# Layer 0's output projection in two halves, and the last expert's work placed between a sweep's gate and its result

## The chip, the cores and the metric

One Trainium2 chip, eight cores. Each core runs the same program on its own sequence of 512 tokens (the batch is 8), with no exchange between cores. A core has TensorE (PE, matmuls; PEld is its weight load), VectorE (DVE), ScalarE (ACT), GpSimd (POOL) and SyncE (SP), which issues the DMAs. The engines run on their own and meet at semaphores: each waits until a counter has reached a number. The metric is the device time of the slowest core in microseconds, lower is better.

## The reference

Four layers; each computes `x = x + s * g` from a layer norm `xn` of x, with s from a sequence mixer and g the SiLU of a feed-forward. Only the end of layer 0 matters here. Its mixer is a recurrent state-space layer whose output y is fed back into the next step, and its feed-forward picks one of eight experts for each token:

```python
def step(carry, inp):
    state, y_prev = carry
    xBC = silu(xBC_t + y_prev @ W_rxbc.T)
    ...
    g = y * silu(z_t)
    ms = jnp.mean(gg * gg, axis=-1, keepdims=True)
    yn = (gg * jax.lax.rsqrt(ms + EPS)).reshape(B, D_SSM) * norm_w
    out_t = yn @ W_out.T
...
gated = a * y + (1.0 - a) * x[None, :, :]
out = jnp.einsum('te,etd->td', onehot, gated)      # the experts, summed over e
...
x = x + s * _silu(ffn)
xn = _layernorm(x, axis=-1)                        # input of layer 1
```

Here s is [tokens, 128], y is [tokens, 256], everything in float32.

## The kernel before, in words

Activations lie transposed: 128 features on the partitions, the core's 512 tokens along the free dimension; y has two such planes (h = 0, 1). The recurrence is not run token by token. All 512 tokens are computed at once from a guess of y, seven times over: two sweeps in bfloat16, five in float32, each feeding its y back into the next. The last sweep (LAST = 6) gives the result, and its difference from the one before is kept to decide whether more are wanted; on this input none are.

One `stage` holds all seven sweeps (`recurrence`). In it each engine has its own written-out order, and nothing is scheduled by a planner. Work is cut along the tokens into HALVES, columns 0 to 255 and 256 to 511. At the end of a sweep, for each half q:

- VectorE `gated(q)` (L1044) multiplies g by silu(z), ScalarE squares it (L914), TensorE sums the squares over the features (`mean_square(q)`, L785), and ScalarE turns that into the scale rs (L917, L919).
- VectorE `fed_back(q)` multiplies g by rs (L1055, which raises `y_done`) and takes the difference to the last y (L1062, into t1).

The experts' matmuls fill TensorE's gaps in the sweeps: `fill(k, place)` issues units in the places named in FILL, and the last four units of all, expert 7's down projection (L661, into bank 7), stand in the last sweep ahead of `mean_square(0)`. VectorE's `weigh(e)` (L943) multiplies an expert's result by its coefficient into a temporary, and POOL's `add_expert(e)` (L828) sums these into `gff`. For expert 7, `weigh` comes after the last sweep, and VectorE adds it itself in two halves (L1093).

After the last sweep:

- TensorE waits for both halves of y (`y_done` 2), then runs the output projection L804: two matmuls of 512 columns, one for each plane, accumulated in bank 0. It raises `out_mm`.
- VectorE weighs expert 7, adds it (L1093, raises `gated`), waits for `out_mm`, and for each half waits for `gate_done` and multiplies projection and gate (L1098); then it adds x0 to each half (L1101, raises `x_out`), finds the largest difference (L1103) and later finishes the norm (L78).
- ScalarE loads the table for SiLU (L925), applies SiLU to the gate in halves (L928, raises `gate_done`), loads the table for logarithm and exponential (L929), and does its part of the norm (L67, L70, L72). Last it copies the differences to Yb (L934).
- TensorE does the norm's two pairs of matmuls (L57, L60) as `x_out` allows; POOL adds the differences to Y (L822) when L934 has written them.
- All engines meet at the stage's barrier, the flag is read, and layer 1's stage starts with its own loads and the matmul L1216.

A matmul in float32 shows as two records for each instruction, so two matmuls are "x4" in the rows.

Of the kernel before, what the change touches and what calls it, by code (L numbers as in the profile page):

```python
# [8 lines left out]
ALU = mybir.AluOpType  # L9
# [36 lines left out]
HALVES = [slice(h * TOK // 2, (h + 1) * TOK // 2) for h in range(2)]  # L46
HALF = TOK // 2
# [33 lines left out]
NE = 8  # L81
# [121 lines left out]
def setup_stage(nc, mem, A, x0, m, start, w, f, memory, bias_dram, signal, w_in, w_dt, raw, conv_w, conv_b, vec, w_out, w_raw, wdt_raw):  # L203
# [9 lines left out]
    GROUPS_OF_BLOCKS = 2 * INNER  # L213
    NORM_BANKS = (0, 1, 2, 3)
    IN_BANK = (0, 1, 2, 0, 1, 2)
# [5 lines left out]
    with stage(nc, *NORM, "x_loaded", "centre_loaded", "ident_loaded", "down_loaded", "swap_loaded", "up_loaded", "rows_loaded", "in_loaded", "mixer_loaded", "set",  # L221
# [98 lines left out]
        def _(pe):  # L320
# [15 lines left out]
            pe.wait_ge(s["x_loaded"], 16)  # L336
            norm_on_tensor(pe, s, mem, x0, NORM_BANKS, 0)
            pe.wait_ge(s["up_loaded"], 16)
# [44 lines left out]
        def _(act):  # L383
# [10 lines left out]
            act.wait_ge(s["set"], 2)  # L394
            norm_on_scalar(act, s, mem, NORM_BANKS)
            act.wait_ge(s["down_loaded"], 32)
# [42 lines left out]
        def _(dve):  # L439
# [18 lines left out]
            across(dve, s, "across", 1, down_coef, NST - 2, 1 << (NST - 2 - INNER), tmp, down, P)  # L458
            norm_on_vector(dve, s, mem, xn, NORM_BANKS)
            move(dve, 0)  # L460
# [103 lines left out]
def newly_weighable(k):  # L564
    return weighable(k)[len(weighable(k - 1)) if k else 0:]
# [8 lines left out]
MIXED = ("rest", "mid", "xe_done", "up_mm", "h_done", "down_mm", "weighted", "summed")  # L574
ENDING = ("diff", "worst_done", "worst_mm", "out_mm", "gated", "gate_done", "scaled", "flag_done", *NORM)
NORM_BANKS = (2, 3, 4, 5)


def recurrence(nc, mem, sweeps, out, w=None, loaded=None, routed=None, later=()):
# [5 lines left out]
    ps = mem["ps"]  # L585
    LAST = len(sweeps) - 1
# [42 lines left out]
    with stage(nc, *PER_SWEEP, *(MIXED if w else ()), *(ENDING if out else ())) as (block, s):  # L629
        def need(engine, name, k, i):  # L630
            engine.wait_ge(s[name], count(name, k, i))
# [11 lines left out]
        def _(pe):  # L643
# [155 lines left out]
                sweep(k, m)  # L799
            if True:  # L800
                g = sweeps[LAST]["g"]
                need(pe, "y_done", LAST, 2)
                for h in range(2):
                    last = pe.matmul(ps[0][:, :], out["w_out"][:, h, :], g[:, h, :], start=(h == 0), stop=(h == 1))  # L804
                last.then_inc(s["out_mm"], 1)
                norm_on_tensor(pe, s, mem, out["x1"], NORM_BANKS, 1)
                pe.wait_ge(s["worst_done"], 1)
                pe.transpose(ps[1][0:1, 0:P], out["worst"][:, :], mem["ident"][:, :]).then_inc(s["worst_mm"], 1)
# [128 lines left out]
        def _(dve):  # L937
            def weigh(e):
                dve.wait_ge(s["down_mm"], e + 1)
                dve.wait_ge(routed["spread"], 16)  # L940
                if e >= 2:
                    dve.wait_ge(s["summed"], e - 1)
                dve.scalar_tensor_tensor(w["tmp"][e % 2], ps[UP_BANKS[e % 2]][:, :], w["b2"][:, e:e + 1], w["cbc"][:, e, :],  # L943
                                         ALU.add, ALU.mult).then_inc(s["weighted"], 1)

            def sweep(k, m):
# [3 lines left out]
                Gm, decay, GM, lda_upto, dtx, dtxe, S, E, g, rs = (m[n] for n in ("Gm", "decay", "GM", "lda_upto", "dtx", "dtxe", "S", "E", "g", "rs"))  # L950
# [90 lines left out]
                def gated(q):  # L1041
                    cols = HALVES[q]
                    need(dve, "t_add", k, q + 1)
                    dve.tensor_tensor(g[:, :, cols], g[:, :, cols], zs[:, :, cols], ALU.mult).then_inc(s["g_done"], 1)  # L1044

                def fed_back(q):
                    cols = HALVES[q]
                    after = slice(1 + cols.start, 1 + cols.stop)
                    scale = rs[:, cols][:, None, :].to_broadcast([P, 2, HALF])
                    need(dve, "rs_done", k, q + 1)  # L1050
                    need(dve, "g_done", k, q + 1)
                    if low:
                        dve.tensor_tensor(m["Yb"][:, :, after], g[:, :, cols], scale, ALU.mult).then_inc(s["fed_back"], 1)
                    else:
                        dve.tensor_tensor(g[:, :, cols], g[:, :, cols], scale, ALU.mult).then_inc(s["y_done"], 1)  # L1055
                        need(dve, "y_done", k, q + 1)
                        need(dve, "y_kept", k, 0)
                        if k < LAST:
                            dve.tensor_tensor(m["Yb"][:, :, after], g[:, :, cols], m["Y"][:, :, cols], ALU.subtract).then_inc(s["fed_back"], 1)  # L1059
                        else:  # L1060
                            need(dve, "ms_mm", k, q + 1)
                            dve.tensor_tensor(m["t1"][:, :, cols], g[:, :, cols], m["Y"][:, :, cols], ALU.subtract).then_inc(s["diff"], 1)  # L1062
# [13 lines left out]
                with_skip(1)  # L1076
                past_added(1)
                gated(1)
                fed_back(0)
                fed_back(1)  # L1080

# [2 lines left out]
            if True:  # L1084
                m = sweeps[LAST]
                t1, rs = m["t1"], m["rs"]
                if w is not None:
                    for e in newly_weighable(LAST + 1):
                        weigh(e)
                    dve.wait_ge(s["summed"], NE - 1)  # L1090
                    dve.wait_ge(s["weighted"], NE)
                    for cols in HALVES:
                        dve.tensor_tensor(out["gate"][:, cols], out["gate"][:, cols], w["tmp"][(NE - 1) % 2][:, cols], ALU.add).then_inc(s["gated"], 1)  # L1093
                dve.wait_ge(s["out_mm"], 1)
                for h, cols in enumerate(HALVES):
                    if w is not None:
                        dve.wait_ge(s["gate_done"], h + 1)
                    dve.tensor_tensor(out["scaled"][:, cols], ps[0][:, cols], out["gate"][:, cols], ALU.mult).then_inc(s["scaled"], 1)  # L1098
                for h, cols in enumerate(HALVES):
                    dve.wait_ge(s["scaled"], h + 1)  # L1100
                    dve.tensor_tensor(out["x1"][:, cols], out["scaled"][:, cols], out["x0"][:, cols], ALU.add).then_inc(s["x_out"], 1)  # L1101
                dve.wait_ge(s["diff"], 2)
                dve.tensor_reduce(out["worst"][:, :], t1[:, :, :].rearrange("p j t -> p (j t)"), AX.X, ALU.max,  # L1103
                                  apply_absolute_value=True).then_inc(s["worst_done"], 1)
                norm_on_vector(dve, s, mem, out["xn"], NORM_BANKS)
                dve.wait_ge(s["worst_mm"], 1)
                dve.tensor_reduce(rs[0:1, 0:1], ps[1][0:1, 0:P], AX.X, ALU.max).then_inc(s["worst_done"], 1)
                dve.wait_ge(s["worst_done"], 2)

                dve.tensor_scalar(rs[0:1, 0:1], rs[0:1, 0:1], SETTLED, None, ALU.is_le).then_inc(s["worst_done"], 1)  # L1110
                dve.wait_ge(s["worst_done"], 3)
                dve.tensor_copy(out["flag"][:, :], rs[0:1, 0:1]).then_inc(s["flag_done"], 1)
                dve.wait_ge(s["flag_done"], 1)
# [1228 lines left out]
```

## Time and profile before

| | us |
|---|---|
| median of 3 runs | 514.39 |
| the three runs | 512.69, 514.39, 542.93 |
| the profiled execution | 513.35 |
| its span on the slowest core (core 4) | 511.4 |
| spans of the eight cores | 505.2 to 511.4 |
| TensorE busy (share of the span) | 427.9 (84%) |
| VectorE busy | 345.2 (68%) |
| ScalarE busy | 295.1 (58%) |
| POOL busy | 188.7 (37%) |

The span is the time from the first to the last instruction of a core; the execution's own time is a little more, since it has what lies around that. Busy time is a mean over all stages. The end of layer 0 lies at about 256 to 275 us of core 4's span, at slightly other times on the other cores. A timeline row reads: start, duration of the whole group of instructions, engine, line, operation, output and input, count, and in brackets how long the engine was idle before it and what ended the idle time. Instructions in one group overlap a little, so a group of two is shorter than twice one. The granted TensorE clock is given as a share of 2.4 GHz: 1.00 is 2.4 GHz, 0.50 is 1.2 GHz.

### The profile page before, as it was taken

What the parts mean: (1) busy time and instruction counts of PE and PEld (TensorE: products, weight loads), DVE (VectorE), ACT (ScalarE), POOL (GpSimd) and SP (SyncE); (2) the same over time, 40 slices, a digit from 0 to 9 for tenths busy, and PEclk for the clock granted to TensorE, in tenths of its full rate; (3) what the DMA queues carried; (4) which work ended last, traced back from release to release, by engine and by line L of the source; (5) the groups of instructions that cost most, each with busy time, mean ns of one, the idle gap of its engine ahead of it and who ended that gap; (6) DMA issues with size and microseconds to landing.
All of it is one profiled execution on the core that took longest, in us unless ns stands there. A gap on an engine that the chain in (4) does not pass through costs nothing. (4 is left out here: it accounts for less than half of the span.)

```text
span 511.4 us, 8611 instructions; the slowest of 8 cores (505.2 to 511.4 us)
## 1 busy us (share of the span) xinstructions
PE 427.9 (84%) x2874; PEld 266.6 (52%) x2874; DVE 345.2 (68%) x920; ACT 295.1 (58%) x681; POOL 188.7 (37%) x211
## 2 busy tenths in 40 slices
PE   3768757879999898998965687799999968899994
PEld 2545633436666566665732345444666343577772
DVE  3594659585656778696965645467888144999994
ACT  4251873545526262626344255648999265899993
POOL 3213188212106061423306600170850013899950
PEclk9586857999999999999966879898999988999997
DMA  7942000830000000000003673166310003600000
GB/s 196 269 154 106 5 1 1 275 110 0 1 1 0 3 0 1 0 2 1 1 0 67 223 196 139 38 156 136 66 24 2 1 10 97 140 1 4 1 3 21
DMA packets 15025, 31.39 MB, mean 61 GB/s; under 512 B 4884, under 2 KB 9316, under 8 KB 14180
## 3 DMA queue, kind: packets, MB, share of 16 engines
q1 hardware_dynamic: 14980, 30.82, 21.8%
q8 instruction: 25, 0.41, 0.4%
q14 instruction: 20, 0.16, 0.1%
HBM read 28.84 MB, written 1.97 MB: 60 GB/s over the span
## 5 line engine op out<-in xcount | busy, mean ns | idle before, releaser
L1655 ACT ACTIVATE l_sc<-l_sc,l_nmax 128x512 f32<-128x512 f32 (+3 forms) x128 | 81.0, 636 | 6.2 <-DVE l_nmax L1720 5.9
L1720 DVE CUSTOM_DVE_ANT_0 l_sc<-bank,l_gb 128x512 f32<-128x512 f32 (+3 forms) x128 | 71.8, 585 | 7.4 <-PE bank L1597 6.7
L1604 PE MATMUL bank<-ident,l_sc 128*128 128x128 f32 x416 | 69.9, 282 | 5.1 <-ACT l_sc L1655 3.9
L1604 PEld LDWEIGHTS bank<-ident,l_sc 128*128 128x128 f32 x416 | 48.6, 142 | 25.9 <-ACT l_sc L1655 22.0
L1688 POOL TENSOR_TENSOR l_gb<-l_position_bias,l_gate 128x512 f32<-128x512 f32 x56 | 58.0, 1061 | 7.9 <-DVE l_nmax L1720 7.8
L834 POOL TENSOR_TENSOR l_lda_upto<-l_upto,l_lda 128x512 f32<-128x512 f32 x20 | 20.2, 1040 | 102.5 <-DVE l_lda L979 102.5
L1597 PE MATMUL bank<-k_stack,q_stack 96*128 96x512 bf16 (+3 forms) x128 | 43.2, 348 | 0.3 <-DMA k_stack<-l_parts_dram_k 0.3
L1584 DVE COPY l_PT<-bank 128x512 f32<-128x512 f32 (+3 forms) x64 | 37.7, 588 | 3.5 <-PE bank L1604 3.0
L653 PE MATMUL bank<-l_xe,l_position_bias 128*128 128x512 f32 x64 | 33.4, 655 | 0.0
L1582 ACT ACTIVATE l_PT<-bank 128x512 f32<-128x512 f32 (+3 forms) x64 | 32.0, 500 | 0.0
L1614 PE MATMUL bank<-l_PT,l_vm 128*32 128x128 f32 x832 | 29.6, 278 | 1.8 <-DVE l_PT L1584 1.8
L1498 POOL MEMSET l_vm<- 128x2048 f32 x2 | 3.6, 1809 | 71.8 <-POOLq L43 71.8
L661 PE MATMUL bank<-l_position_bias 128*128 128x512 f32 x64 | 30.1, 593 | 0.0
L236 POOL TENSOR_TENSOR l_GM<-l_act,l_coef 128x128 f32<-128x128 f32 x28 | 12.0, 449 | 38.3 <-PE bank L247 30.3
L914 ACT ACTIVATE l_t<-l_g 128x512 f32<-128x512 f32 (+1 forms) x14 | 8.7, 622 | 29.3 <-DVE l_g L1044 29.3
L688 PE MATMUL bank<-l_Yb,l_w_r 128*128 128x256 bf16 x208 | 24.7, 273 | 0.0
L1655 ACT ACTIVATION_READ_ACCUMULATOR l_sc<-l_sc,l_nmax 128x1 f32 x128 | 24.7, 193 | 0.0
L1614 PEld LDWEIGHTS bank<-l_PT,l_vm 128*32 128x32 f32 x832 | 20.9, 110 | 7.2 <-ACT l_PT L1582 4.0
L1023 DVE TENSOR_TENSOR l_GM<-l_decay,l_Gm 128x512 f32<-128x512 f32 (+1 forms) x28 | 23.5, 838 | 0.0
L1677 POOL TENSOR_TENSOR l_gb<-w_rel,w_slope 128x512 f32<-128x512 f32 x16 | 16.2, 1040 | 15.4 <-DVE l_nmax L1720 15.3
L688 PEld LDWEIGHTS bank<-l_Yb,l_w_r 128*128 128x128 bf16 x208 | 19.6, 98 | 3.1 <-DVE l_Yb L1059 0.8
L247 PE MATMUL bank<-l_g,l_GM 128*128 128x129 f32 x56 | 11.7, 354 | 9.3 <-ACT l_GM L234 3.8
(389 smaller groups left out, 959.3 us busy)
## 6 DMA issues: line engine op xcount, KB each, us to landing
l_position_bias<-l_bias_rows_dram SPq DMA_DIRECT2D x16, 448.0 KB, 6.6
l_position_bias<-in_w SPq DMA_DIRECT2D x2, 2048.0 KB
l_xe<-moe_pick SPq DMA_DIRECT2D x1, 2048.0 KB, 8.9
l_position_bias<-moe_coef SPq DMA_DIRECT2D x1, 2048.0 KB, 9.7
l_share<-l_share_dram SPq DMA_DIRECT2D x4, 512.0 KB, 6.2
q_stack<-l_parts_dram_q SPq DMA_DIRECT2D x2, 864.0 KB
k_stack<-l_parts_dram_k SPq DMA_DIRECT2D x6, 288.0 KB
l_parts_dram_q<-l_parts SPq DMA_DIRECT2D x6, 128.0 KB, 1.7
```

The lines of the kernel that those rows point to most:

```text
L653: pe.matmul(bank[:, :], w["w1"][:, e, f * P:(f + 1) * P], w["xe"][:, e, :], start=(e == 0), stop=False)
L661: last = pe.matmul(ps[UP_BANKS[e % 2]][:, :], w["w2"][:, e, f, :], w["h"][:, f, :], start=(f == 0), stop=(f == FT - 1))
L688: last = pe.matmul(ps[n][:, HALVES[q]], w_r[:, part, h, p * P:(p + 1) * P], Yb[:, h, HALVES[q]], start=(h == 0 and part == 0), stop=(h == ...
L1023: dve.tensor_tensor(GM[:, c, :, :], decay[:, c, :, :], Gm[:, c, :][:, None, :].to_broadcast([P, NHM, P]), ALU.mult).then_inc(s["GM_done"], 1)
L1582: engine.activation(dst, src, ACT.Copy).then_inc(s["act_copied"], 1)
L1584: engine.tensor_copy(dst, src).then_inc(s[copier(n) + "_copied"], 1)
L1597: pe.matmul(ps[SCORE_BANKS[n % NBUF]][:, 0:k], stacks[0][:, g, c, i * P:(i + 1) * P], stacks[1][:, g, c, 0:k], start=True, stop=True).then ...
L1604: last = pe.transpose(ps[TURN_BANKS[n % NTURN]][:, j * P:(j + 1) * P], sc[:, n % RING_TILES, j * P:(j + 1) * P], mem["ident"][:, :])
L1614: last = pe.matmul(ps[OUT_BANK][cols, i * P:(i + 1) * P], vm[:, g, j, cols], PT[:, m % 2, c, j, :], start=False, stop=(g == GROUPS - 1 and ...
L1655: act.activation(sc[:, n % RING_TILES, 0:k], sc[:, n % RING_TILES, 0:k], ACT.Exp, scale=-1.0, bias=nmax[:, n:n + 1], accum_out=rsum[:, i, ...
L1688: pool.tensor_tensor(t["gb"][:, n % n_gate, :], bias(h, i), gate[:, i, h:h + 1].to_broadcast([P, NT]), ALU.mult).then_inc(s["pool_gated"], 1)
L1720: dve.tensor_tensor_reduce(sc[:, n % RING_TILES, 0:k], mem["ps"][SCORE_BANKS[n % NBUF]][:, 0:k], b, 1.0, 3e38, ALU.add, ALU.min, nmax[:, n ...
```

## The change

The output projection is split along the tokens. TensorE waits for the first half of y, runs two matmuls of 256 columns into bank 6, then waits for the second half and runs two more into bank 7; each pair raises `out_mm`. VectorE's block for the last expert (`weigh`, the two waits, the two additions L1093) moves from behind the last sweep to between `gated(1)` and `fed_back(0)` of the last sweep. The products L1098 then wait for their own half of the projection.

```diff
+OUT_BANKS = (6, 7)
...
                 g = sweeps[LAST]["g"]
-                need(pe, "y_done", LAST, 2)
-                for h in range(2):
-                    last = pe.matmul(ps[0][:, :], out["w_out"][:, h, :], g[:, h, :], start=(h == 0), stop=(h == 1))
-                last.then_inc(s["out_mm"], 1)
+                for q, cols in enumerate(HALVES):
+                    need(pe, "y_done", LAST, q + 1)
+                    for h in range(2):
+                        last = pe.matmul(ps[OUT_BANKS[q]][:, 0:HALF], out["w_out"][:, h, :], g[:, h, cols], start=(h == 0), stop=(h == 1))
+                    last.then_inc(s["out_mm"], 1)
...
                 gated(1)
-                fed_back(0)
-                fed_back(1)
-
-            for k, m in enumerate(sweeps):
-                sweep(k, m)
-            if True:
-                m = sweeps[LAST]
-                t1, rs = m["t1"], m["rs"]
-                if w is not None:
+                if k == LAST and w is not None:
                     for e in newly_weighable(LAST + 1):
                         weigh(e)
                     dve.wait_ge(s["summed"], NE - 1)
                     dve.wait_ge(s["weighted"], NE)
                     for cols in HALVES:
                         dve.tensor_tensor(out["gate"][:, cols], out["gate"][:, cols], w["tmp"][(NE - 1) % 2][:, cols], ALU.add).then_inc(s["gated"], 1)
-                dve.wait_ge(s["out_mm"], 1)
+                fed_back(0)
+                fed_back(1)
+
+            for k, m in enumerate(sweeps):
+                sweep(k, m)
+            if True:
+                m = sweeps[LAST]
+                t1, rs = m["t1"], m["rs"]
                 for h, cols in enumerate(HALVES):
+                    dve.wait_ge(s["out_mm"], h + 1)
                     if w is not None:
                         dve.wait_ge(s["gate_done"], h + 1)
-                    dve.tensor_tensor(out["scaled"][:, cols], ps[0][:, cols], out["gate"][:, cols], ALU.mult).then_inc(s["scaled"], 1)
+                    dve.tensor_tensor(out["scaled"][:, cols], ps[OUT_BANKS[h]][:, 0:HALF], out["gate"][:, cols], ALU.mult).then_inc(s["scaled"], 1)
```

## Rows read from the trace of the kernel before

**Rows 1.** The page: busy times, and the shares of the chain by engine.
```profile
PE 427.9 (84%) x2874; PEld 266.6 (52%) x2874; DVE 345.2 (68%) x920; ACT 295.1 (58%) x681; POOL 188.7 (37%) x211
...
ACT 11%; PE 2%; DMA 2%; issue 1%; DVE 1%; SPq 0%; DVEq 0%
```

**Rows 2.** The list of cores: span and mean granted TensorE clock.
```profile
core 3: 510.2 us, clock 0.917
core 4: 511.4 us, clock 0.904
```

**Rows 3.** Timeline of core 4, TensorE: start, duration, work, idle before.
```profile
258.19 1.13 PE L785 MATMUL bank<-l_t,ones 128*128 128x256 f32 x4 [1.53 <-ACT l_t L914]
261.06 3.78 PE L804 MATMUL bank<-l_g,l_w_out 128*128 128x512 f32 x4 [1.74 <-DVE l_g L1055]
266.02 2.07 PE L57 MATMUL bank<-x,centre 128*128 128x256 f32 x4 [1.18 <-DVE x L1101]
...
275.54 2.08 PE L1216 MATMUL bank<-xa,w_cn_w 128*128 128x256 f32 x4 [5.53 <-issue]
```

**Rows 4.** Timeline of core 4, VectorE.
```profile
256.33 0.69 DVE L1044 TENSOR_TENSOR l_g<-l_g,l_zs 128x512 f32<-128x512 f32 x1
...
260.31 0.69 DVE L1055 TENSOR_TENSOR l_g<-l_g,l_rs 128x512 f32<-128x512 f32 x1 [1.24 <-ACT l_rs L919]
261.04 0.69 DVE L1062 TENSOR_TENSOR l_t<-l_g,l_Y 128x512 f32<-128x512 f32 x1
261.65 0.74 DVE L943 SCALAR_TENSOR_TENSOR ln_rs<-bank,l_b,l_position_bias 128x512 f32<-128x512 f32 x1
262.50 0.76 DVE L1093 TENSOR_TENSOR l_gff<-l_gff,ln_rs 128x256 f32<-128x256 f32 x2
264.88 0.76 DVE L1098 TENSOR_TENSOR ln_sq<-bank,l_gff 128x256 f32<-128x256 f32 x2 [1.62 <-PE bank L804]
265.55 0.75 DVE L1101 TENSOR_TENSOR x<-ln_sq,l_x 128x256 f32<-128x256 f32 x2
```

**Rows 5.** Timeline of core 4, ScalarE.
```profile
260.30 1.28 ACT L925 ACT_TABLE_LOAD   x1
262.95 0.75 ACT L928 ACTIVATE l_gff<-l_gff 128x256 f32<-128x256 f32 x2 [1.37 <-DVE l_gff L1093]
...
267.28 0.38 ACT L67 ACTIVATE ln_xc<-bank 128x256 f32<-128x256 f32 x1 [2.27 <-PE bank L57]
...
270.67 1.13 ACT L934 ACTIVATE l_Yb<-l_t 128x512 bf16<-128x512 f32 x2
```

**Rows 6.** Timeline of core 4, earlier in the last sweep, all engines.
```profile
241.51 1.28 ACT L887 ACT_TABLE_LOAD   x1
...
242.80 0.23 ACT L889 ACTIVATE l_small<-l_small 128x32 f32<-128x32 f32 x1
...
246.79 1.27 POOL L828 TENSOR_TENSOR l_gff<-l_gff,ln_sq 128x512 f32<-128x512 f32 x1
...
254.77 1.02 PE L661 MATMUL bank<-l_position_bias 128*128 128x512 f32 x2
```

**Rows 7.** Windows of core 4: length, busy by engine, granted clock, DMA, GB/s.
```profile
261.00:262.00 1.00, 0.94 (x1) 0.50 (x2) 0.97 (x3) 0.58 (x1) 0.00 (x0) 0.50 0.00 0
```

**Rows 8.** Timeline of core 0, the same stretch.
```profile
256.50 0.69 DVE L1055 TENSOR_TENSOR l_g<-l_g,l_rs 128x512 f32<-128x512 f32 x1 [1.24 <-ACT l_rs L919]
...
259.14 0.75 ACT L928 ACTIVATE l_gff<-l_gff 128x256 f32<-128x256 f32 x2 [1.37 <-DVE l_gff L1093]
259.66 0.76 DVE L1098 TENSOR_TENSOR ln_sq<-bank,l_gff 128x256 f32<-128x256 f32 x2 [0.22 <-ACT l_gff L928]
...
260.80 1.13 PE L57 MATMUL bank<-x,centre 128*128 128x256 f32 x4 [1.57 <-DVE x L1101]
...
264.76 1.13 ACT L934 ACTIVATE l_Yb<-l_t 128x512 bf16<-128x512 f32 x2
```

**Rows 9.** Line L804 of core 3: duration in ns min/median/max, first and last start.
```profile
L804 PE MATMUL bank<-l_g,l_w_out x4: 592/592/697, 256.8 to 258.2; 128*128 128x512 f32 x4
```

More of the change, by code:

```diff
@@ L1078, in sweep @@
                 gated(1)
+                if k == LAST and w is not None:
+                    for e in newly_weighable(LAST + 1):
+                        weigh(e)
+                    dve.wait_ge(s["summed"], NE - 1)
+                    dve.wait_ge(s["weighted"], NE)
+                    for cols in HALVES:
+                        dve.tensor_tensor(out["gate"][:, cols], out["gate"][:, cols], w["tmp"][(NE - 1) % 2][:, cols], ALU.add).then_inc(s["gated"], 1)
                 fed_back(0)
@@ L1086, in _ @@
                 t1, rs = m["t1"], m["rs"]
-                if w is not None:
[L1088 to L1093, printed above, removed]
-                dve.wait_ge(s["out_mm"], 1)
                 for h, cols in enumerate(HALVES):
+                    dve.wait_ge(s["out_mm"], h + 1)
                     if w is not None:
                         dve.wait_ge(s["gate_done"], h + 1)
-                    dve.tensor_tensor(out["scaled"][:, cols], ps[0][:, cols], out["gate"][:, cols], ALU.mult).then_inc(s["scaled"], 1)
+                    dve.tensor_tensor(out["scaled"][:, cols], ps[OUT_BANKS[h]][:, 0:HALF], out["gate"][:, cols], ALU.mult).then_inc(s["scaled"], 1)
                 for h, cols in enumerate(HALVES):
```

## The prediction

> **What bounds the kernel now.** I read the busy shares first: TensorE is busy 84% of the span, but that is an average over four layers, and the page's chain of waits, followed back from the last instruction, adds up to only 17% of the span [rows 1]. Neither says what sets the end of layer 0. So I went to the list of cores (core 4 sets the span with 511.4 us, core 3 has 510.2 [rows 2]) and then, on core 4, to the timeline of each engine from 256 to 276 us. There one chain can be followed by eye, since each start is the end of one other piece of work plus a few hundredths.
>
> Call T0 the start of the second half of L1055 (multiply g by its scale), 260.31 us on core 4 [rows 4]. TensorE starts the projection at 261.06, T0 + 0.75, after 1.74 us in which it waited for exactly that result, and streams for 3.78 us [rows 3]. VectorE takes the product up at 264.88 (L1098), with 1.62 us idle before it [rows 4]. Two L1098 and the first L1101 later TensorE starts the norm at 266.02, T0 + 5.71 [rows 3]. From there ScalarE follows (L67, then the two L934 at 270.67 [rows 5]), POOL adds what L934 wrote, the stage's barrier falls, and the first matmul of layer 1 starts at 275.54 [rows 3]. Nothing in that tail waits for anything but the link before it, so what is taken off ahead of 266.02 comes off the start of layer 1.
>
> The last expert's work lies beside this: L943 at 261.65 and L1093 at 262.50 run on VectorE while TensorE streams [rows 4]. But ScalarE had its table for the gate at 261.58 and stood idle 1.37 us for L1093 [rows 5]. That hardly hurts where the product comes at 264.88; it would as soon as the product is early.
>
> **The change part by part.**
>
> 1. The expert block (one L943, two L1093) moves to behind the second L1044, which starts at 256.33. By the present starts, L1062 to L943 is 0.61 us, L943 to L1093 is 0.85, and two halves of 256 columns take 0.67 from start to start of the next work (L1098 at 264.88, L1101 at 265.55) [rows 4]. So the first L1055 starts at 256.33 + 0.61 + 0.85 + 0.67 = 258.46. Before, it started as soon as ScalarE had its scale; now it is late for that, but it isn't on the chain. Its L1062 follows 0.73 later (260.31 to 261.04) and ends by 259.88. The second L1055 is not held: its scale comes at 260.31 whatever VectorE does, which leaves 0.43 us of cover. Beyond that the block would cost one for one.
>
> 2. The waits that move with the block: the last expert's matmuls (L661, the last two start at 254.77 and take 1.02, so 255.79) and POOL's last sum (L828, ends 248.06) [rows 6]. Both lie over 1 us ahead of 256.94, where L943 would start, so they cost nothing. Behind them on VectorE stand L1055 and L1062 of the first half, and for these wait TensorE's first half and nothing else that is due before 259.3.
>
> 3. The first half of the projection, two matmuls of 256 columns into bank 6. The same shape is L785: four records in 1.13 us at the high clock, ending 259.32 [rows 3]. Its operand is ready at 258.46 + 0.75 = 259.21, TensorE is free at 259.3: it starts there, T0 - 1.0, in what is now an idle gap.
>
> 4. The second half, after T0 + 0.75. At the high clock it costs 1.13. At the low one the nearest row is L57, four records of 256 columns in 2.07 [rows 3]. In this execution core 4 had 0.50 of full speed from 261 to 262 us, that is 1.2 GHz, after two gaps of 1.5 and 1.74 us with 1.13 us of work between them [rows 3, 7]. I take the low clock for core 4, as there, so the second product is at VectorE at T0 + 0.75 + 2.07 + 0.04 = T0 + 2.86 (0.04 is the step from 264.84 to 264.88). Should the clock be low from the first half on, eight records of 256 columns are the 3.78 us of L804, from T0 - 1.0: T0 + 2.8, the same.
>
> 5. The gate. L1093 is now done before the table load L925 ends at 261.58, so L928 starts at 261.60, T0 + 1.29, not 262.95 [rows 5]. On core 0, where the gate came last, L1098 started 0.52 after L928 (259.14 to 259.66) [rows 8]. So the first L1098 can start at T0 + 1.81 and the second at about T0 + 2.15: the gate is early enough at the low clock, and is itself the bound at the high one. That a table is usable at once shows elsewhere in this trace: L887 ends at 242.79 and L889 starts at 242.80 [rows 6]. The Trainium skill speaks against this (ScalarE: Activation LUTs, What ACT_TABLE_LOAD costs): about 1283 ns of load, which the trace confirms with 1.28, and some 1380 ns of drain for each switch, which these two rows don't show. By that page L928 would start 1.38 later, and the sum would be 1.2 us smaller.
>
> 6. New order at the end, low clock: second L1098 at T0 + 2.86. From the second L1098 to L57 is now 266.02 - 264.88 - 0.34 = 0.80 [rows 3, 4]. L57 starts at T0 + 3.66 in place of T0 + 5.71: **2.05 us less**. High clock: second L1098 at T0 + 2.15, L57 at T0 + 2.95, in place of core 0's 260.80 - 256.50 = 4.30 [rows 8]: **1.35 us less**.
>
> 7. The other table load, L929, which takes ScalarE back to the norm's functions, starts behind L928, at about 261.60 + 0.75 = 262.35, and takes 1.28 like L925, to 263.65. L67 needs it and comes 1.26 after L57 (266.02 to 267.28 [rows 3, 5]), so at 265.23: hidden. At the high clock L67 comes 0.73 behind L57, at T0 + 3.68 against T0 + 3.34, still hidden by 0.34.
>
> 8. More instructions: four matmuls for two, with as many weight loads. Columns in all are the same, and the starts and loads lie within the rows of L785 and L57 that I used. New banks 6 and 7 are free: the last expert's L943 reads bank 7 ahead of both results on the same engine. No DMA is moved.
>
> Sum: core 4 goes from 511.4 to 509.35 and core 3, whose projection ran at the high clock (0.59 us a record [rows 9] against 3.78 / 4 on core 4), so 1.35, from 510.2 to 508.85. The slowest core is still core 4. The profiled execution took 513.35 us, 1.95 more than its span; less 2.05 that is **511.3 us**. The median of the three runs shown is 514.39, and the two undisturbed ones among them, 512.69 and 514.39, lie about the profiled one.
>
> **The rivals.**
>
> - The clock stays up on core 4. For: the idle 1.74 us ahead of L804 are largely filled. Then L57 starts at T0 + 2.95, 2.76 less, and the way from L57 to L934, 4.65 on core 4 (266.02 to 270.67), becomes 3.96 as on core 0 (260.80 to 264.76 [rows 8]), 0.69 less. But core 3 then sets the span with 508.85: 510.8 us. Against: the activity ahead of the fall changes by only a few tenths of a microsecond. The Trainium skill (TensorE: Matmul & The Clock Gate, Why this matters for your kernels) asks for no long idle gaps between bursts, which favours this rival; the trace agrees so far that core 4 had lost the high clock right behind its gaps [rows 7]. Chance 0.22.
> - The gain is lost to the clock later; this one ends on the other side. Core 4 takes 10.36 from T0 to L934 (270.67), core 0 takes 8.26 (264.76) [rows 5, 8]: a low spell over this stretch costs 2.1 us. If moving the work brings core 4, or a core close behind it, one more such spell in a stage bound by TensorE, the time is 513.4; with two it is 515.5 (511.3 + 2.1, + 4.2). It decides from one spell on. For: cores 3 and 4 run one program and differ by 1.2 us [rows 2]. Against: nothing ties later spells to this edit. Chance 0.16.
> - The table isn't usable right behind its load. All that L928 itself shows is a start 1.37 after it [rows 5]; were that the table's own and not L1093's, L928 would stay at T0 + 2.64, the first L1098 at T0 + 3.16, the second at T0 + 3.50, L57 at T0 + 4.30: 1.41 less at the low clock and nothing at the high one, where core 3 keeps 510.2: 512.1 us. Rows 6 speak against it. The drain that the Trainium skill names (page and section of step 5) speaks for it. Chance 0.03.
> - The block on VectorE holds up the second L1055: the expert's operands late by more than 1.15 + 0.43 us. It would eat the gain from 2.05 us beyond that. Rows 6 have them on time. Chance 0.03, some 513.5 us.
> - The halves bring nothing, as something else sets the barrier. The rows show nothing else at work there. Chance 0.03, 513.35 us.
>
> **How the numbers follow.** The forecast has 0.53. The cases lie between 510.8 and 515.5; runs of one kernel lie 0.85 about their middle, by the two undisturbed ones. I leave out the second spell and the farthest tail below: 509.2 to 514.2. Two per cent (10 us), about what a measurement of this kernel can tell from no change, are five times the sum. Every case above is within 2%: same 0.96, faster 0.02, slower 0.02, these for clocks that fall otherwise as a whole.
>
> **What would show it.** In the changed trace, on a core with T0 taken at the second L1055: the expert's L943 right behind the second L1044, the first L1055 about 0.8 later than before, the second still within 0.05 of ScalarE's L919; first projection half starting at T0 - 1.0, L928 within 0.05 of the end of its table load; L57 at T0 + 3.66 (low) or T0 + 2.95 (high); layer 1's first matmul some 2.05 or 1.35 earlier against T0. The forecast is wrong if the second L1055 waits for VectorE, if L928 starts well after its table, or if the stages from layer 1 on take longer than before by more than a microsecond on the slowest core.

## The result and the profile after

The changed kernel takes 0.9947 of the time of the one before, with a 95% interval of 0.9925 to 0.9970, from 20 executions of each; on the 514.2 us of the kernel before that is 2.7 us less (1.5 to 3.9). It is faster by less than 2%. Some executions of either kernel run several per cent longer, with the cores of a die at a lower granted clock, and the ratio leaves them out. The profiled execution took 510.28 us with a span of 508.3; before it was 513.35 and 511.4. The other rows of the page hardly moved: TensorE is busy 424.9 us (84%), VectorE 345.0 (68%), ScalarE 295.2 (58%), and the chain that ended last has the shares of before.

The list of cores of the kernel after, to be read beside [rows 2]:

```profile
core 0: 508.3 us, clock 0.907
...
core 4: 503.7 us, clock 0.933
```

The slowest core is now core 0; the others end 4 to 8 us earlier. Its T0 is 260.52, about where core 4 had it before, so it is the one to compare with [rows 3 to 5]. The timeline of core 0 after, from the last gate to layer 1's first matmul, VectorE, ScalarE and TensorE together (L1044 of before is now L1046, L943 is L945, L1093 is L1087, L1055 is L1057, L804 is L806, L925 and L928 are L927 and L930, L1098 is L1100, L1216 is L1218):

```profile
256.55 0.69 DVE L1046 TENSOR_TENSOR l_g<-l_g,l_zs 128x512 f32<-128x512 f32 x1
...
257.16 0.74 DVE L945 SCALAR_TENSOR_TENSOR ln_rs<-bank,l_b,l_position_bias 128x512 f32<-128x512 f32 x1
...
258.01 0.76 DVE L1087 TENSOR_TENSOR l_gff<-l_gff,ln_rs 128x256 f32<-128x256 f32 x2
...
258.69 0.68 DVE L1057 TENSOR_TENSOR l_g<-l_g,l_rs 128x512 f32<-128x512 f32 x1
...
259.43 1.13 PE L806 MATMUL bank<-l_g,l_w_out 128*128 128x256 f32 x4
...
260.51 1.28 ACT L927 ACT_TABLE_LOAD   x1
260.52 0.69 DVE L1057 TENSOR_TENSOR l_g<-l_g,l_rs 128x512 f32<-128x512 f32 x1 [0.43 <-ACT l_rs L921]
...
261.27 1.13 PE L806 MATMUL bank<-l_g,l_w_out 128*128 128x256 f32 x4 [0.72 <-DVE l_g L1057]
261.81 0.72 ACT L930 ACTIVATE l_gff<-l_gff 128x256 f32<-128x256 f32 x2
262.32 0.76 DVE L1100 TENSOR_TENSOR ln_sq<-bank,l_gff 128x256 f32<-128x256 f32 x2 [0.38 <-ACT l_gff L930]
262.54 1.28 ACT L931 ACT_TABLE_LOAD   x1
...
263.47 1.85 PE L57 MATMUL bank<-x,centre 128*128 128x256 f32 x4 [1.06 <-DVE x L1103]
...
264.50 0.38 ACT L67 ACTIVATE ln_xc<-bank 128x256 f32<-128x256 f32 x1 [0.68 <-PE bank L57]
...
272.76 2.07 PE L1218 MATMUL bank<-xa,w_cn_w 128*128 128x256 f32 x4 [5.52 <-issue]
```

The norm starts at 263.47 - 260.52 = T0 + 2.95 and layer 1 at T0 + 12.24; core 4 of before had T0 + 5.71 and T0 + 15.23. Both halves of the projection take 1.13 us, the high clock's figure. All eight cores look alike in this: their norm starts at T0 + 2.94 or 2.95, and on seven of them the clock stays high through the norm too, so that layer 1 starts at T0 + 11.36 or 11.37.

That is not all of it. From layer 1's first matmul to the last instruction nothing was changed. Before, the eight cores took 235.86 to 241.04 us for it (span less the start of L1216); now they take 235.5 to 236.4. Windows from layer 1's first matmul on, with lengths of 3, 3, 4, 5, 5 us, on core 3 of the kernel before, the one that took longest (columns: length, busy by engine, granted clock, DMA share, GB/s):

```profile
269.16:272.16 3.00, 3.00 (x6) 1.83 (x6) 2.85 (x8) 1.85 (x3) 3.00 (x2) 0.53 0.60 156
272.16:275.16 3.00, 1.50 (x7) 0.58 (x6) 2.96 (x10) 1.16 (x3) 3.00 (x3) 1.00 1.04 271
275.16:279.16 4.00, 1.62 (x5) 1.25 (x6) 3.56 (x9) 0.00 (x0) 4.00 (x3) 0.53 0.58 149
279.16:284.16 5.00, 5.00 (x10) 1.13 (x8) 0.22 (x1) 1.18 (x3) 4.26 (x3) 0.50 0.93 282
284.16:289.16 5.00, 4.67 (x15) 3.44 (x14) 2.14 (x4) 1.03 (x3) 0.00 (x0) 0.50 0.54 141
```

and the same windows of core 4 after, which stands for all eight:

```profile
267.86:270.86 3.00, 3.00 (x6) 1.85 (x6) 2.85 (x8) 1.85 (x3) 3.00 (x2) 0.50 0.62 131
270.86:273.86 3.00, 2.27 (x7) 0.82 (x6) 2.96 (x10) 1.16 (x3) 3.00 (x3) 0.75 0.98 299
273.86:277.86 4.00, 1.63 (x5) 1.25 (x6) 3.55 (x9) 0.00 (x0) 4.00 (x3) 0.74 0.46 160
277.86:282.86 5.00, 5.00 (x21) 2.33 (x20) 1.78 (x4) 1.41 (x4) 4.26 (x3) 0.87 0.98 315
282.86:287.86 5.00, 3.58 (x13) 2.29 (x12) 2.72 (x9) 1.85 (x4) 0.00 (x0) 0.81 0.55 114
```

In the first 10 us VectorE is the busy engine (2.85 and 2.96 of 3 us), and it does the same work in both whatever TensorE's clock. From 10 to 15 us TensorE is busy all the time; there core 3 of before had 0.50 of full speed and got 10 matmul records through, core 4 after had 0.87 and got 21.

Where the time goes shows at the norm that ends layer 1 (L57 again). TensorE's rows for it, on core 3 and core 4 of before and then on core 4 after:

```profile
316.64 2.07 PE L57 MATMUL bank<-x,centre 128*128 128x256 f32 x4 [2.70 <-DVE x L1412]
...
318.13 2.08 PE L57 MATMUL bank<-x,centre 128*128 128x256 f32 x4 [2.70 <-DVE x L1412]
...
310.35 2.08 PE L57 MATMUL bank<-x,centre 128*128 128x256 f32 x4 [2.76 <-DVE x L1414]
```

That is 47.48, 42.59 and 42.49 us behind layer 1's first matmul. Over the two kernels and all the experiments below, 104 cores in all, the window from 10 to 15 us behind layer 1's first matmul sorts the cores without overlap. In 45 of them the granted clock there is 0.80 to 0.89, and this norm comes after 42.4 to 43.0 us; in 59 it is 0.50, and the norm comes after 44.1 to 47.7. I call the first kind the good pattern. Layer 2 then takes 91.9 to 92.5 us on every core, and what is left 100.4 to 104.1 on cores of either kind, but for six cores of the last section. So the difference between the kinds arises in layer 1.

So two things changed: the way from T0 to layer 1, and when TensorE is at the low clock in layer 1. The experiments take them apart.

### The profile page after: what moved, and what is told of

The parts are those of the page before. It is cut to its first block and busy times, and to the rows that moved or that the text cites. A ratio compares the mean times of both kernels' runs of the same rounds, so it can differ in the third digit from the quotient of the medians.

```text
span 508.3 us, 8618 instructions; the slowest of 8 cores (500.2 to 508.3 us)
## 1 busy us (share of the span) xinstructions
PE 424.9 (84%) x2876; PEld 266.1 (52%) x2878; DVE 345.0 (68%) x920; ACT 295.2 (58%) x681; POOL 189.0 (37%) x211
## 5 line engine op out<-in xcount | busy, mean ns | idle before, releaser
L236 POOL TENSOR_TENSOR l_GM<-l_act,l_coef 128x128 f32<-128x128 f32 x28 | 12.2, 453 | 38.0 <-PE bank L247 29.9
L654 PEld LDWEIGHTS bank<-l_xe,l_position_bias 128*128 128x128 f32 x64 | 12.5, 211 | 13.2 <-issue 11.7
```

The lines of the kernel that those rows point to most:

```text
L654: pe.matmul(bank[:, :], w["w1"][:, e, f * P:(f + 1) * P], w["xe"][:, e, :], start=(e == 0), stop=False)
```

## The experiments

Columns of this table, worked out from each kernel's timelines: cores at the low clock in the projection, start of the norm and of layer 1 behind T0, and the time from layer 1's first matmul to the end. The last column compares with the kernel before, run on the same chip. Cores at 0.81 in the last layer (last section) are left out of the time to the end, and block_longer's T0 lies itself 0.38 later than ScalarE's scale.

| kernel | low cores | norm, T0 + | layer 1, T0 + | to the end | ratio, 95% interval |
|---|---|---|---|---|---|
| before, profiled twice | 8 of 16 | 4.30 or 5.71 | 12.73 to 15.24 | 235.6 to 241.8 | 1 |
| after, profiled three times | 0 of 24 | 2.93 to 2.95 | 11.35 to 12.39 | 235.2 to 236.5 | 0.9947, 0.9953, 0.9968 |
| split_only | 0 of 8 | 4.30, 4.31 | 12.90 to 13.83 | 236.8 to 241.8 | 1.0043 (1.0011 to 1.0075) |
| move_only | 2 of 8 | 3.90 or 5.71 | 12.32 to 15.25 | 235.8 to 241.4 | 1.0018 (0.9999 to 1.0037) |
| gap_filled | 0 of 8 | 4.30, 4.31 | 12.72 to 13.19 | 236.3 to 239.1 | 0.9997 (0.9982 to 1.0012) |
| block_longer | 6 of 8 | 2.72 or 3.7 to 3.9 | 11.14 to 12.33 | 235.5 to 239.3 | 0.9963 (0.9908 to 1.0018) |
| barrier_later | 0 of 8 | 2.93, 2.94 | 13.34 to 14.40 | 237.6 to 240.6 | none |
| tail_filled | 0 of 8 | 2.94 | 11.36 to 12.42 | 235.4 to 238.5 | 0.9967 (0.9917 to 1.0018) |
| keep_later | 0 of 8 | 2.94 | 9.80 to 10.85 | 236.9 to 240.6 | 0.9977 (0.9915 to 1.0038) |
| keep_later_filled | 0 of 8 | 2.93, 2.94 | 9.79 to 9.83 | 237.5 to 241.3 | 1.0033 (1.0021 to 1.0046) |

**The two parts alone.** split_only has the halves but leaves the expert's block where it was:

```diff
-OUT_BANKS = (6, 7)
+OUT_BANKS = (6, 0)
...
                 gated(1)
-                if k == LAST and w is not None:
...
                 t1, rs = m["t1"], m["rs"]
+                if w is not None:
+                    for e in newly_weighable(LAST + 1):
+                        weigh(e)
```

> The projection runs in two halves, but the last expert's block stays behind the last sweep (second half into bank 0, since the expert's product still waits in bank 7). T0 is the start of the second multiplication of g by its scale. Theory (gate and projection are two chains of which the later one sets the norm; the first half also fills TensorE's gap): the gate is as late as before, so the first product of L1098's kind starts at T0 + 3.16 and the norm at T0 + 4.30 on every core, never T0 + 5.71; the median falls by some 1.0 to 1.5 us against the kernel before, from the cores that had the low clock. Rival (the halves alone bring it all): the norm starts at T0 + 2.95 and the median falls by 2.7 us.

On all eight cores the norm starts at T0 + 4.30. Timeline of core 4 of split_only (T0 is 259.52):

```profile
260.27 1.13 PE L806 MATMUL bank<-l_g,l_w_out 128*128 128x256 f32 x4 [0.88 <-DVE l_g L1057]
...
262.16 0.75 ACT L930 ACTIVATE l_gff<-l_gff 128x256 f32<-128x256 f32 x2 [1.38 <-DVE l_gff L1095]
262.68 0.76 DVE L1100 TENSOR_TENSOR ln_sq<-bank,l_gff 128x256 f32<-128x256 f32 x2 [0.22 <-ACT l_gff L930]
...
263.83 2.08 PE L57 MATMUL bank<-x,centre 128*128 128x256 f32 x4 [2.43 <-DVE x L1103]
```

The projection is done at 261.40 and its product waits until 262.68 for the gate: the halves gain only what they give back to cores that had the low clock. But the whole is 2.2 us slower than before (0.0043 of 514), not 1 to 1.5 faster. That was a miss, and it isn't in this stage: the late cores 4 and 5 lost it behind layer 1's start, where they took 240.65 and 241.83 us to the end and core 4 of before took 235.86. All eight cores had 0.50 in the window from 10 to 15 us. (In this profile core 2 ended last, at 515.8, for the reason in the last section; core 5 ended at 515.5 without it.)

move_only has the block moved and the projection whole:

```diff
-                for q, cols in enumerate(HALVES):
-                    need(pe, "y_done", LAST, q + 1)
...
+                need(pe, "y_done", LAST, 2)
+                for h in range(2):
+                    last = pe.matmul(ps[0][:, :], out["w_out"][:, h, :], g[:, h, :], start=(h == 0), stop=(h == 1))
+                last.then_inc(s["out_mm"], 1)
```

> The last expert's block stands between gate and result, but the projection is one piece of 512 columns that waits for both halves. Theory: TensorE's gap is back, so on some of the eight cores the projection takes 3.78 us (low clock) and the norm starts at T0 + 5.71; on the others it takes 1.98 and the norm starts at T0 + 3.91. The median falls by 0 to 0.4 us. Rival (the move of the expert brings it all): the norm starts at T0 + 2.95 and the median falls by 2.7 us. Rival on the clock (which cores are low has nothing to do with the gap): as many low cores as in the changed kernel, that is none.

Timelines of move_only, core 4 (T0 260.29) and then core 0 (T0 256.54):

```profile
261.04 3.78 PE L805 MATMUL bank<-l_g,l_w_out 128*128 128x512 f32 x4 [1.74 <-DVE l_g L1056]
...
264.86 0.76 DVE L1099 TENSOR_TENSOR ln_sq<-bank,l_gff 128x256 f32<-128x256 f32 x2 [3.15 <-PE bank L805]
...
257.28 1.98 PE L805 MATMUL bank<-l_g,l_w_out 128*128 128x512 f32 x4 [1.74 <-DVE l_g L1056]
...
259.30 0.75 DVE L1099 TENSOR_TENSOR ln_sq<-bank,l_gff 128x256 f32<-128x256 f32 x2 [1.35 <-PE bank L805]
```

Now the product waits for the projection and the early gate is worth 0.40 us on a high core (T0 + 3.90 for 4.30) and nothing on a low one. Each part alone leaves the other chain in place; both together give 1.36 on a high core. The two chains meet in one instruction. The time, expected to fall by 0 to 0.4 us, came out 0.9 longer (between 0.1 less and 1.9 more), so no gain shows. The six high cores start layer 1 at T0 + 12.3, all of them without the good pattern, and took 238.1 to 241.4 us from there.

**The gap and the clock.** gap_filled is the kernel before with matmuls that nobody reads in TensorE's gap:

```diff
+                for n in range(3):
+                    pe.matmul(ps[6][:, 0:HALF], mem["ones_mean"][:, :], out["x0"][:, 0:HALF], start=True, stop=True)
                 need(pe, "y_done", LAST, 2)
```

> The kernel before, with three matmuls of 256 columns whose result nobody reads put ahead of the wait for both halves, so that TensorE has work in its gap of 1.74 us. Theory (the gap costs the high clock): the projection takes 1.98 us on all eight cores, the norm starts at T0 + 4.30 to 4.4, and layer 1's first matmul at about T0 + 12.2 to 13; the median falls by 1.0 to 1.5 us although work was added. Rival (the clock fell by chance): about half of the cores at 3.78 us as in the kernel before, and the median the same or up by 0.1.

Timeline of gap_filled, core 4:

```profile
262.86 1.46 PE L803 MATMUL bank<-l_x,ones_mean 128*128 128x256 f32 x6
...
264.76 1.99 PE L806 MATMUL bank<-l_g,l_w_out 128*128 128x512 f32 x4 [0.44 <-DVE l_g L1057]
```

The projection takes 1.98 or 1.99 on all eight cores, on four of them after T0 of over 260. Put together: where TensorE idles the 1.74 us (before, move_only), 10 of 24 cores had the low clock; where half the projection or useless work fills it (gap_filled, split_only, and all runs of the changed projection but block_longer), 0 of 72. The way to layer 1 got 2.5 us shorter on a core that would have been low (12.72 for 15.23), as expected. But the whole stayed where it was (0.9997), another miss at the same place: the late core 3 started layer 1 at 273.06, 2.5 before core 4 of before, and took 238.24 from there. Six of the eight cores lacked the good pattern.

block_longer takes away the cover of step 1:

```diff
                         dve.tensor_tensor(out["gate"][:, cols], out["gate"][:, cols], w["tmp"][(NE - 1) % 2][:, cols], ALU.add).then_inc(s["gated"], 1)
+                    dve.tensor_tensor(E[:, :, P:], E[:, :, P:], E[:, :, P:], ALU.max)
                 fed_back(0)
```

> The changed kernel with one more VectorE operation of 128x768 (a maximum of E with itself) behind the last expert's block, some 0.9 us. The cover of 0.43 us behind which the block was to lie is gone: the second multiplication by the scale starts some 0.45 us after ScalarE has the scale. Theory: the gate doesn't move (it hangs on the table load), so the first 0.23 us of that are still free: the norm starts 3.17 us after ScalarE's scale is ready, where it was 2.95. Rival (one for one from the first tenth on): 3.4.

Timeline of block_longer, core 0 (ScalarE's scale was ready at 254.69, so T0 is 0.38 late):

```profile
252.88 0.95 DVE L1088 TENSOR_TENSOR l_E<-l_E 128x768 f32<-128x768 f32 x1
253.74 0.69 DVE L1057 TENSOR_TENSOR l_g<-l_g,l_rs 128x512 f32<-128x512 f32 x1
254.46 0.69 DVE L1064 TENSOR_TENSOR l_t<-l_g,l_Y 128x512 f32<-128x512 f32 x1
...
254.49 3.50 PE L806 MATMUL bank<-l_g,l_w_out 128*128 128x256 f32 x8 [0.76 <-DVE l_g L1057]
...
255.07 0.68 DVE L1057 TENSOR_TENSOR l_g<-l_g,l_rs 128x512 f32<-128x512 f32 x1
...
258.83 1.13 PE L57 MATMUL bank<-x,centre 128*128 128x256 f32 x4 [0.85 <-DVE x L1104]
```

On the two cores that stayed high the norm starts 2.72 + 0.38 = 3.10 after the scale: of 0.38 us, 0.16 shows, since the gate hangs on the table load and doesn't move. That is near the theory's 3.17 and not the rival's 3.4. Not expected was the rest: the first half now comes 0.87 later, TensorE's gap is back with 0.76 us, and six of eight cores fell to the low clock, with the norm 4.1 to 4.3 us after the scale. So work that hides behind the cover from the second half still delays the first half, and with it TensorE; delays between 0 and 0.87 us were not tried. Here the low cores are not repaid in layer 1: the six lack the good pattern and took 238.6 to 239.3 us from layer 1 on, the two high ones have it and took 235.5 and 235.7.

**Where layer 1 starts.** barrier_later holds the stage's end for two POOL operations and changes nothing else:

```diff
                 keep(LAST, j)
+            for n in range(2):
+                pool.tensor_tensor(w["xe"][:, n, :] if w else sweeps[0]["E"][:, n, :], out["x0"][:, :], out["x0"][:, :], ALU.add)
```

> The changed kernel with two more additions of 128x512 on POOL behind its last work of the stage (their result is not read), 1.09 us each, so that the barrier and layer 1's start come 2.2 us later and nothing else in layer 0 moves. Theory (the moment at which layer 1 starts, against the steps in which TensorE's clock changes, decides how long layer 1 runs at the low clock): layer 1's first matmul at T0 + 13.5, and from there to the end not the 235.5 to 236.4 us of the changed kernel but 237 to 241 on most cores that came early; the mean over the cores rises by more than 2.2 us, by 3 to 5. Rival (the rest of the kernel does not care when it starts): 235.5 to 236.4 on all cores, and every time up by 2.2 us.

Layer 1 starts 1.98 us later against T0. Windows of barrier_later, core 2, from layer 1's start on:

```profile
267.94:270.94 3.00, 3.00 (x6) 1.85 (x6) 2.86 (x8) 1.84 (x3) 3.00 (x2) 0.50 0.64 164
270.94:273.94 3.00, 1.67 (x7) 0.58 (x6) 2.96 (x10) 1.16 (x3) 3.00 (x3) 0.97 1.02 375
273.94:277.94 4.00, 1.62 (x5) 1.25 (x6) 3.55 (x9) 0.00 (x0) 4.00 (x3) 0.57 0.32 72
277.94:282.94 5.00, 5.00 (x10) 1.13 (x8) 0.22 (x1) 1.18 (x3) 4.26 (x3) 0.50 0.96 298
```

This is the pattern of core 3 before: the clock is back early, in a stretch where VectorE is the bound, and gone when TensorE is busy. Core 6 has it too; on the others the clock comes back only from 6 to 10 us and is at 0.50 from 10 to 15 all the same. All six cores that were not otherwise disturbed took 237.6 to 240.6 us to the end; not one had the 235.2 to 236.5 of the changed kernel. From T0 to the end these six took 252.4 us on average, the eight cores after 247.4: the 2.0 us of delay cost 5.0, where 3 to 5 were expected. Its four executions (518.43 to 543.66) give no ratio, so this rests on the traces.

keep_later goes the other way. It takes the last copies on ScalarE and additions on POOL out of the stage; they stand ahead of each further sweep, which this input doesn't need:

```diff
             with nc.Fori(0, TOK - SWEEPS):
+                with stage(nc, "copied", "kept") as (block, s):
+                    @block.scalar
+                    def _(act):
+                        act.activation(m["Yb"][:, :, 1:], m["t1"][:, :, :], ACT.Copy).then_inc(s["copied"], 1)
...
-            for j in range(2):
-                keep(LAST, j)
```

> The changed kernel with the last copies to Yb on ScalarE and the last additions to Y on POOL taken out of the stage and put in front of each further sweep, which this input doesn't need. Theory: the barrier no longer waits for POOL (its end was 2.8 us behind the start of the copies) but for VectorE's flag, about 0.9 us earlier: layer 1's first matmul at T0 + 10.4 instead of T0 + 11.36. What the whole gains depends on the clock in layer 1: with 235.5 to 236.4 us from there to the end it is 0.9 us; if the earlier start changes the pattern of the clock, it can be a loss of 1 to 4. Rival: no effect at T0 + 11.36, as something else holds the barrier.

Layer 1 starts at T0 + 9.80, 1.56 us earlier than after; I had expected 0.9. No gain over the changed kernel shows (0.9977, 0.9915 to 1.0038, against 0.9947 to 0.9968): all eight cores took 236.9 to 240.6 to the end. Windows of keep_later, core 2, the first three from layer 1's start and the one at 10 us:

```profile
264.99:267.99 3.00, 3.00 (x6) 1.85 (x6) 2.85 (x8) 1.85 (x3) 3.00 (x2) 0.50 0.52 79
267.99:270.99 3.00, 2.90 (x7) 0.96 (x6) 2.96 (x10) 0.79 (x3) 3.00 (x3) 0.50 0.95 241
270.99:274.99 4.00, 1.61 (x6) 0.69 (x6) 3.74 (x9) 0.40 (x1) 4.00 (x3) 0.93 0.83 233
274.99:279.99 5.00, 5.00 (x12) 1.97 (x12) 0.69 (x1) 1.41 (x4) 4.26 (x3) 0.50 0.76 153
```

Seven cores look like this, and layer 1's norm comes 44.1 to 44.2 us behind its first matmul, 1.6 later than on most cores after: just what the earlier start had gained. Core 0 has the pattern of core 2 of barrier_later instead, and there the norm comes after 47.6 us.

tail_filled tries to keep the clock up at the start of layer 1, with idle work behind the norm:

```diff
                 pe.transpose(ps[1][0:1, 0:P], out["worst"][:, :], mem["ident"][:, :]).then_inc(s["worst_mm"], 1)
+                for n in range(6):
+                    pe.matmul(ps[0][:, 0:HALF], mem["ones_mean"][:, :], out["x0"][:, 0:HALF], start=True, stop=True)
```

> The changed kernel with six matmuls of 256 columns, whose result nobody reads, behind TensorE's last work of the stage, where it is idle for some 5 us up to layer 1. They take 3.4 us at the high clock, so they end before the barrier. Theory (the low clock at layer 1's start is due to this idle time): TensorE is at the high clock at layer 1's first matmuls (0.50 of full speed before), and from there to the end takes 1 to 2 us less than 235.5, unless the fall only comes later in layer 1. Rival: the clock is low at the start all the same, or the time stays the same to 0.5 us.

Timeline of tail_filled, core 4, and its windows from there on:

```profile
266.54 1.13 PE L1220 MATMUL bank<-xa,w_cn_w 128*128 128x256 f32 x4 [3.42 <-issue]
```

```profile
266.54:269.54 3.00, 2.19 (x8) 1.30 (x9) 2.86 (x8) 1.99 (x4) 3.00 (x2) 1.00 0.57 96
269.54:272.54 3.00, 1.22 (x4) 0.40 (x3) 2.96 (x10) 0.94 (x2) 3.00 (x3) 0.81 0.99 276
272.54:276.54 4.00, 1.63 (x5) 1.25 (x6) 3.56 (x9) 0.00 (x0) 4.00 (x3) 0.50 0.56 194
```

The first matmuls of layer 1 run at the high clock (1.13 for 2.08), and it brings nothing: 236.06 us to the end on this core, and 236.15 on core 3, the other one at 1.00 for the whole first window. The 1 to 2 us less that were expected don't show on any core. VectorE sets the pace there. The low clock at layer 1's start is free; the one ten microseconds later is not: core 6 had 0.50 there and took 238.52 us.

keep_later_filled joins the two, with five such matmuls behind keep_later's norm:

```diff
+                for n in range(5):
+                    pe.matmul(ps[0][:, 0:HALF], mem["ones_mean"][:, :], out["x0"][:, 0:HALF], start=True, stop=True)
```

> The kernel whose last copies and additions stand ahead of further sweeps (keep_later), with five matmuls of 256 columns, whose result nobody reads, behind TensorE's last work of the stage (2.85 us at the high clock). Theory: keep_later lost its 1.56 us in layer 1, which took 236.9 to 240.6 us to the end for 235.4 to 236.4 in the changed kernel, as TensorE's low clock fell differently; with TensorE busy up to the barrier the low clock at the start of layer 1 is gone or shifted, and if the pattern with 235.5 to 236.5 us comes back on most cores, the median is 1 to 1.5 us under the changed kernel. Rival (the low clock then comes in a worse place): 237 or more from layer 1's first matmul to the end, and no gain over the changed kernel.

The rival holds: 237.5 to 241.3 us to the end on all eight cores, and 1.0033 of the time of before although layer 1 starts at T0 + 9.8. Core 3 had 1.00 in the first 6 us, then 0.54 and 0.50 up to 15 us. Three more cores had 1.00 for these 6 us, the other four 0.50 in the first 3, and all eight 0.50 from 10 to 15.

**The two kernels again.** The changed kernel ran twice more:

> The changed kernel once more, on the chip that the three others use. Theory: the projection's halves take 1.13 us each on all eight cores, the norm starts at T0 + 2.95, layer 1's first matmul at T0 + 11.4 on most cores and up to T0 + 12.3; the median is 2 to 3 us under the kernel before. Rival (eight high cores were luck): on two or more cores the second half takes about 2.07 us and the norm starts at T0 + 3.66.

> The changed kernel a third time, beside keep_later_filled. Theory: norm at T0 + 2.94 on all cores, layer 1's first matmul at T0 + 11.36 or up to T0 + 12.3, and 235.4 to 236.4 us from there to the end on every core that no other disturbance hits. Rival: on two or more cores 237 to 241, so that the even figures so far were luck.

Ratios 0.9953 (0.9921 to 0.9985) and 0.9968 (0.9948 to 0.9987). All 16 further cores have the norm at T0 + 2.93 to 2.95, and all but two take 235.2 to 236.5 us from layer 1 on. The kernel before once more, at 0.9995 (0.9982 to 1.0009) against the other executions of this kernel:

> The kernel before, for its eight cores a second time. Theory: some of the cores (it was four of eight) at the low clock in the projection with 3.78 us, the norm at T0 + 5.71 and layer 1 at T0 + 15.23, and from there 235.8 to 237 us to the end; the others at the high clock with T0 + 4.30 and 12.7 to 13.2, and 237 to 241 us to the end, so that both kinds end close to each other. Rival (no such tie): the time to the end doesn't depend on the clock in the projection.

Again four of eight cores are low in the projection. The eight low cores of both profiles took 236.6 us on average from layer 1 on (one of them 238.95, the others 235.6 to 237.0), the eight high ones 239.4 (237.2 to 241.8). All eight low cores have the good pattern and none of the high ones. So before, a core that lost 2.1 us or more to the low clock on the way to layer 1 mostly got them back behind it. (The 238.95 was lost behind layer 2, not in layer 1.)

## Why the prediction was right, and where it was not

The forecast was 511.3 us, 2.05 less than the profiled execution of before; the measured gain is 2.7 us (1.5 to 3.9). The sign and the size came out, within the interval. By its own steps:

- Step 1: the first L1057 starts at T0 - 1.83 (256.33 + 2.13 was T0 - 1.85), and VectorE stood idle 0.43 us ahead of the second one for ScalarE's scale, the cover as worked out.
- Step 2: L945 starts 0.61 behind L1046 and waits for nothing.
- Step 3: the first half starts at T0 - 1.09 and takes 1.13.
- Step 5: L927 ends at 261.79, L930 starts at 261.81, and the first product at T0 + 1.80 (1.81 forecast). So the rival in which the table isn't usable at once falls on 24 cores. One sum in this step was wrong, though no forecast rests on it: with the gate 1.38 later, as assumed there, the second product would have come at T0 + 3.53, 0.67 after the low clock's T0 + 2.86, and core 3 would have kept its 510.2. That makes the gain 0.85 us smaller, not 1.2.
- Step 7: the second load ends at 263.82, 0.68 ahead of L67 at the low clock in the norm, hidden.
- **Step 4 missed.** It took the low clock for core 4 and priced the second half at 2.07. No core of 24 had it; the half costs 1.13 everywhere. The norm starts at T0 + 2.95, the figure that step 6 gave for the high clock, and not at T0 + 3.66. What failed is its reason, given against the first rival, that the activity ahead of the fall changes by only a few tenths of a microsecond. It changed by 1.13 us of work in a gap of 1.74, and that mattered: half a projection in the gap took the share of low cores from 8 of 16 to 0 of 24, and 0.87 us of delay brought it back to six of eight. The first rival, with 0.22, had this mechanism right.
- **The premise of the sum missed too**, that the stages from layer 1 on take what they took. On a core they take 235.2 to 236.5 us, where it was 235.6 to 241.8. This was the second rival's place, with the sign turned: the clock later in the kernel gave time instead of taking it. barrier_later and keep_later show that on this kernel a start of layer 1 that is 2 us later or 1.6 earlier loses it again.

Both misses worked towards a larger gain, and yet the forecast is close. The metric is the slowest core. On each of the two chips on which the changed kernel ran again, the mean span over all cores fell, from 508.7 to 505.2 us and from 508.1 to 505.2, by 3 to 3.5 us, but the slowest core's median span only by 2.0, from 511.9 to 509.9 and from 511.8 to 509.8. Before, the cores that reached T0 late, behind 258 us, all had the good pattern in layer 1: core 4 ended at 260.31 + 15.23 + 235.86 = 511.40. Such a core gains its 3.0 us on the way and nothing behind (after: 260.52 + 12.24 + 235.54 = 508.30). Most early cores gain in both places and don't set the time. In the changed kernel some executions still have a core at 511 to 512 us; no profile caught one, so where it loses them is open. (In gap_filled one core reached T0 only at 264.01; with 12.2 and 235.5 such a core would end at 511.7. That it is this was not shown.) That the forecast of 2.05 us lies so close to the 2.0 by which the medians fell is luck: it was worked out with a clock that none of the 24 cores had, and without the change in layer 1.

What remains open is what brings the good pattern. All 24 cores of the changed kernel have it, with layer 1 at T0 + 11.35 to 12.39, and none with the start at 9.8 or 13.3. But the start alone doesn't decide: the six high cores of move_only start at T0 + 12.3 too and lack it, and the low cores of before have it at T0 + 15.2. So something else counts as well. The clock's course ahead of the start is the nearest candidate, and no experiment took the two apart.

## What to carry to other kernels

Where two chains meet in one instruction, work out both arrival times for every state of the clock: here each half of the edit alone was worth 0 to 0.4 us on a high core, and both together 1.36. A gap of under 2 us on TensorE can cost more in clock than in time, and a microsecond saved ahead of a stage that TensorE bounds can be lost or doubled in it, so read the granted clock by windows behind the change, not only at it. And when the metric is the slowest of eight, follow the cores that arrive late: the mean core gained more than the time did.

## What the runs showed of the hardware that was not expected

Where the low clock falls matters more than how much of it there is. Core 4 of tail_filled had the high clock for 3 us more than cores of the changed kernel and reached layer 1's norm no earlier (42.8 us behind its first matmul, for 42.5), while the cores of keep_later, low from 10 to 15 us, reached it 1.6 to 5.1 us later.

Beside 1.00 and 0.50 some cores had a third level for the whole last layer. Windows of the same 20 us, split_only's core 0 and then its core 2:

```profile
440.00:460.00 20.00, 20.00 (x269) 15.06 (x268) 20.00 (x56) 20.00 (x53) 18.66 (x19) 1.00 0.02 4
...
440.00:460.00 20.00, 20.00 (x232) 15.66 (x221) 17.43 (x48) 17.73 (x48) 16.95 (x17) 0.81 0.08 17
```

Core 2 took 246.8 us from layer 1 to the end, core 0 236.8. Both end layer 2 136.2 us behind layer 1's first matmul, so the 10 us between them, 110.6 for 100.6, lie behind that, where this level is. It came in pairs: cores 2 and 3 here, 0 and 1 in barrier_later and in after_again. The Trainium skill (TensorE: Matmul & The Clock Gate, Seeing it yourself) tells of a clock of 13/16, that is 0.81, for a whole die once three of its cores run dense matmuls. The level agrees; here two cores of a die had it and the other two ran at 1.00.
